# Other queues, another order and a longer spread for one pass over w_proj

### What is the reference?

```python
def layernorm(x): return (x - mean(x)) / sqrt(var(x) + 1e-5)

def ternarize(w):
    a = max(mean(abs(w)), 1e-5)
    return a * where(w > 0.7 * a, 1, where(w < -0.7 * a, -1, 0))

# x: [16, 2048, 2048], W: [4096, 2048], w_fc: [5120, 2048], w_proj: [2048, 5120]
g, v = split(layernorm(x) @ W.T + b)
hidden = scan over time of h[t] = sigmoid(g)[t] * h[t-1] + tanh(v)[t]
x = x + layernorm(hidden)
h = square(relu(layernorm(x) @ ternarize(w_fc).T))
out = x + layernorm(h @ ternarize(w_proj).T)
```

### Which lines change?

The slab loads of the w_proj pass and the stores of its result are begun by GpSimd instead of SyncE, and the stores of h by SyncE instead of GpSimd; the slab semaphores of that pass are new ones. In the ternary half a slab load comes ahead of the store in the list. The pass takes 0.85 of a step at each product step in its first half instead of 0.95, and 0.62 instead of 0.74 in its second, and may run into the first four blocks of the last chunk (i = 9 to 6); the first five loads of the ternary w_proj move from the head of that chunk to the end of block 5. The eight transposing loads for a next chunk stand at other product steps, over five blocks instead of four.

```diff
@@ -106,6 +106,7 @@
     {2: (10, 12), 3: (13, 14), 4: (15, 16), 5: (17, 18), 6: (19,)},
     {9: (12, 10), 8: (11, 8), 7: (9, 6), 6: (7, 4), 5: (5,)},
 )
+X3_AT = ((1, 2), (1, 4), (2, 6), (3, 2), (3, 4), (4, 6), (5, 2), (5, 4))
 WX_MADE = {2: (8, 9), 3: (10, 11), 4: (12, 13), 5: (14, 15), 6: (16, 17), 7: (18, 19), 8: (0, 1), 9: (2, 3)}
 PIECE = {(1, 1): 0, (1, 2): 1, (2, 2): 2, (2, 1): 3}
 OPERAND_OF = {1: 0, 2: 1, 4: 2, 7: 3, 5: 4, 6: 5, 3: 6}
@@ -221,9 +222,9 @@
         do("mean_sq")
         phase[0] = "tern"
         for n in range(2 * HT):
+            slab_ahead(n, 240)
             if n and n % 2 == 0:
                 do("pj_store", n // 2 - 1)
-            slab_ahead(n, 240)
             if n == 0:
                 do("pj_sign", 0)
             do("pj_tern", n)
@@ -526,7 +527,7 @@
                     back_slot(NA - 1, n)
                     if n < 5:
                         wr_in(0, 5 + n)
-                    prep_two(0.95)
+                    prep_two(0.85)
                     if n in (8, 9, 10, 13):
                         wx_make({8: 4, 9: 5, 10: 6, 13: 7}[n])
                     if n in (14, 15):
@@ -542,17 +543,13 @@
 
     for q in range(NF):
         end = q == NF - 1
-        if end:
-            drain(PREP2)
-            for m, c in ((3, 0), (3, 1), (1, 0), (1, 1), (5, 0)):
-                do("w7_in", m, c)
         order = list(range(NPL, HH // 2)) if not q else list(range(HH // 2))[::1 - 2 * (q % 2)]
         for i in order:
             for g in (2 * i, 2 * i + 1):
                 wr_used(q, g)
             for m in seven(q, i):
-                if not end:
-                    prep_two(0.95 if phase[0] == "abs" else 0.74)
+                if not end or i > 5:
+                    prep_two(0.85 if phase[0] == "abs" else 0.62)
                 if i == order[0]:
                     if m == 1:
                         do("t_make", q, 7)
@@ -564,8 +561,8 @@
                     elif m == 3:
                         do("t_make", q + 1, 6)
                 at = order.index(i)
-                if not end and 1 <= at <= 4 and m in (2, 3):
-                    do("x3_in", q + 1, 2 * (at - 1) + (m == 3))
+                if not end and (at, m) in X3_AT:
+                    do("x3_in", q + 1, X3_AT.index((at, m)))
                 if not q and i in WX_MADE:
                     if m == 5:
                         wx_make(WX_MADE[i][0])
@@ -575,6 +572,11 @@
                 wr_in(q, g)
             if end:
                 past = lambda g: [("seven", q, g, 4)]
+                if i == 6:
+                    drain(PREP2)
+                elif i == 5:
+                    for m, c in ((3, 0), (3, 1), (1, 0), (1, 1), (5, 0)):
+                        do("w7_in", m, c)
                 if i == 4:
                     slot_free += [(0, past(9)), (1, past(9))]
                     a_in(0, 1, 1)
@@ -726,7 +728,7 @@
 
 
         d_const, d_xin, d_xs, d_xh = sem("d_const"), sem("d_xin"), sems("d_xs", 3), sem("d_xh")
-        d_w, d_slab, d_turn = sems("d_w", NW), sems("d_slab", 3), sems("d_turn", 2)
+        d_w, d_slab, d_slab2, d_turn = sems("d_w", NW), sems("d_slab", 3), sems("d_slab_b", 3), sems("d_turn", 2)
         d_xr, d_x1, d_q, d_wr = sems("d_xr", 2), sems("d_x1", 2), sems("d_q", 3), sems("d_wr", NSL)
         d_ws, d_x3, d_hs, d_q7, d_w7 = sems("d_ws", 4), sems("d_x3", 4), sems("d_hs", NST), sems("d_q7", 2), sems("d_w7", 7)
         d_pc, d_xb, d_out = sems("d_pc", NPC), sems("d_xb", 2), sems("d_out", 2)
@@ -773,6 +775,11 @@
 
         def slab_of(m):
             return (NW_IN + m) % 3
+
+        def slab_landed(m):
+            if m < 160:
+                return d_slab[slab_of(m)], 16 * (m // 3 + 1)
+            return d_slab2[slab_of(m)], 16 * ((m - 160) // 3 + 1)
 
         def x3_landed(q, c):
             return d_x3[q % 2 * 2 + c - 1], 16 * TF // 2 * (q // 2 + 1)
@@ -838,7 +845,7 @@
                         if n >= NW:
                             p.wait_ge(*cast_sem(n - NW))
                         e.dma_start(out=stage[n % NW], in_=w_d[n // 4, n // 2 % 2, n % 2]).then_inc(d_w[n % NW], 16)
-                    elif what == "slab_in":
+                    elif what == "slab_in" and at[0] < 160:
                         m, = at
                         i, s, n = slab_of(m), m // 160, m % 80
                         if m < 3:
@@ -863,14 +870,18 @@
                         p.wait_ge(s_fc_tern, n + 1)
                         e.dma_start(out=wr_d[n // 4][:, PIECE[n // 2 % 2 + 1, n % 2 + 1], :],
                                     in_=qst[n % 3][:, :]).then_inc(d_q[n % 3], 16)
-                    elif what == "pj_store":
...
+                    elif what == "h_store":
+                        kind, q, a, r = at
+                        if kind == "fc":
+                            i = w.hst["fc", a, r]
+                            p.wait_ge(s_fin, 2 * w("fin", "fc", 2 * a + 1 + HH * (r - 1), 2))
+                        else:
+                            i = w.hst["seven", q, a, r]
+                            p.wait_ge(s_fin, 2 * w("fin", "seven", q, 2 * a + 1, (r, 2 if r == 1 else 1)))
+                            p.wait_ge(s_squared, w("squared", "seven", q, 2 * a + 1, (r, r)))
+                        ht = 2 * a + HH * (r - 1)
+                        e.dma_start(out=h_d[q * TF:(q + 1) * TF, :, ht * P:(ht + HG) * P].rearrange("a p c -> p a c"),
+                                    in_=hst[i][:, :, :, :].rearrange("p a s b -> p a (s b)")).then_inc(d_hs[i], 16)
                     elif what == "wr_in":
                         q, g = at
                         i = w.wr[g, q]
@@ -1431,7 +1442,7 @@
                         s, n = at
                         m = 160 * s + n
                         i = slab_of(m)
-                        p.wait_ge(d_slab[i], 16 * (m // 3 + 1))
+                        p.wait_ge(*slab_landed(m))
                         if s:
                             p.wait_ge(s_mean_sum, 1)
                         e.activation(out=slab[i][:, :], in_=slab[i][:, :], func=AF.Abs,
@@ -1443,7 +1454,7 @@
                     elif what == "fc_sign":
                         n, = at
                         m = 80 + n
-                        p.wait_ge(d_slab[slab_of(m)], 16 * (m // 3 + 1))
+                        p.wait_ge(*slab_landed(m))
                         if n < 3:
                             p.wait_ge(s_trans, w("trans", 0, TA - 1, NP - 1))
                         else:
@@ -1561,18 +1572,34 @@
...
-                    elif what == "h_store":
...
+                    elif what == "slab_in" and at[0] >= 160:
...
+                        else:
+                            p.wait_ge(s_pj_tern, m - 242)
+                        if i == 0 and m % 160 >= 80:
+                            p.wait_ge(s_mean_mm, s + 1)
+                        src = wpj_d[n // 40, n // 2 % HH, n % 2] if s else wfc_d[n // 4 + HH * (n // 2 % 2), n % 2]
+                        e.dma_start(out=slab[i][:, :], in_=src).then_inc(d_slab2[i], 16)
+                    elif what == "pj_store":
+                        u, = at
+                        k, c, g = u % 2, u // HH, u % HH
+                        p.wait_ge(s_pj_sum, 3 * (u + 1))
+                        e.dma_start(out=w7_d[0:2, :, c, g, :].rearrange("a p n -> p a n"),
+                                    in_=q4[k][:, 0::3, :]).then_inc(d_q7[k], 16)
+                        e.dma_start(out=w7_d[2:7, :, c, g, :].rearrange("a p n -> p a n"),
+                                    in_=q5[k][:, :, :]).then_inc(d_q7[k], 16)
```

More of the change, by code:

```diff
@@ L1563, in _ @@
                         e.dma_start(out=xh_d[k * TA + tt], in_=xn3[:, :]).then_inc(d_xh, 16)
-                    elif what == "h_store":
[L1565 to L1568, removed]
-                        else:
[L1570 to L1575, removed]
+                    elif what == "slab_in" and at[0] >= 160:
+                        m, = at
+                        i, s, n = slab_of(m), m // 160, m % 80
+                        if m < 3:
+                            p.wait_ge(s_wgate, DONE_W)
+                            p.wait_ge(s_wvalue, DONE_W)
+                            p.wait_ge(d_x1[1], 16)
+                            p.wait_ge(s_norm3, w("norm3", 0, 1))
+                        elif m < 83:
+                            p.wait_ge(s_abs, m - 2)
+                        elif m < 163:
+                            p.wait_ge(s_fc_tern, m - 82)
+                        elif m < 243:
+                            p.wait_ge(s_abs, m - 82)
+                        else:
+                            p.wait_ge(s_pj_tern, m - 242)
[11 more added lines that the diff above has]
+                                    in_=q5[k][:, :, :]).then_inc(d_q7[k], 16)
```

### What does the profiler show before the change?

How to read it: one execution, slowest core, us unless ns; L and a number is a source line. 1 busy time by engine, 2 the same in 40 slices (tenths; PEclk the granted TensorE clock), 3 DMA queues, 4 the chain that set the end, 5 groups by cost and what they waited for, 6 DMA issues and landing times.

```text
span 3051.4 us, 49251 instructions; the slowest of 8 cores (3019.7 to 3051.4 us)
## 1 busy us (share of the span) xinstructions
PE 2951.0 (97%) x17764; PEld 1759.0 (58%) x17764; DVE 1743.1 (57%) x2553; ACT 1172.6 (38%) x1851; POOL 277.1 (9%) x438
## 2 busy tenths in 40 slices
PE   6999999999999998998999799999999999999998
PEld 5888989898998643443443344444444444444443
DVE  3365566777777565646897653324444544554454
ACT  4445665555554455654544443331111111111111
POOL 0011111111111110000000000000000000000000
PEclk8889999999999999999999899999999999999999
DMA  9879988887888899789669735335323333333332
GB/s 285 248 231 279 285 289 246 262 244 241 255 269 218 272 269 277 220 233 255 199 195 257 229 104 191 119 110 202 118 99 108 126 121 96 116 123 119 104 113 78
DMA packets 297985, 595.37 MB, mean 195 GB/s; under 512 B 141328, under 2 KB 187536, under 8 KB 283664
## 3 DMA queue, kind: packets, MB, share of 16 engines
q1 hardware_dynamic: 263152, 432.81, 49.1%
q0 software_dynamic: 34592, 159.40, 14.0%
HBM read 397.62 MB, written 163.05 MB: 184 GB/s over the span
## 4 chain that ended last, share of the span: by engine, by line
PE 78%; DMA 8%; DVE 5%; SPq 4%; issue 3%; ACT 2%; POOL 0%; DVEq 0%; ACTq 0%; POOLq 0%
PE psA L1008 25%; PE psA L1094 16%; PE psB L1094 16%; PE psB L1077 9%; PE psA L1077 9%; DMA slab<-wpj 6%; SPq L914 3%; PE psB L1033 2%; DVE q L1221 1%; PE psA L1051 1%; DVE st L1105 1%; DVE q L1232 1%; DVE zb L1275 0%; SPq L860 0%; DVE st L1157 0%
## 5 line engine op out<-in xcount | busy, mean ns | idle before, releaser
L1008 PE MATMUL psA<-xnT,wt 128*128 128x256 bf16 x8192 | 939.2, 278 | 3.2 <-ACT xnT L1404 1.9
L1008 PEld LDWEIGHTS psA<-xnT,wt 128*128 128x128 bf16 x8192 | 815.2, 100 | 109.8 <-issue 4.3
L1094 PE MATMUL psA<-w,hs 128*128 128x512 fp8e4 x1600 | 351.2, 379 | 0.0
L1094 PE MATMUL psB<-w,hs 128*128 128x512 fp8e4 x1600 | 351.2, 379 | 0.0
L1149 DVE TENSOR_TENSOR_SCAN hTr<-gt,hTr 128x256 f32<-128x256 f32 x246 | 181.5, 742 | 281.5 <-ACT hTr L1419 276.6
L1077 PE MATMUL psB<-xq,wr 128*128 128x512 bf16 x1208 | 281.4, 383 | 24.5 <-ACT zb L1480 24.4
L1077 PE MATMUL psA<-xq,wr 128*128 128x512 bf16 x1224 | 281.6, 385 | 16.3 <-ACT zb L1480 16.3
L1094 PEld LDWEIGHTS psA<-w,hs 128*128 128x128 bf16 x1600 | 156.6, 98 | 188.8
L1094 PEld LDWEIGHTS psB<-w,hs 128*128 128x128 bf16 x1600 | 156.5, 98 | 188.8
L1414 ACT ACTIVATE gt<-psA,bT_sb 128x256 f32<-128x256 f32 x256 | 119.9, 468 | 302.4 <-PE psA L1008 293.7
L1077 PE MATMUL psB<-xt,wr 128*128 128x512 bf16 x992 | 226.4, 380 | 6.7 <-ACT zb L1480 5.1
(11 more groups left out here) (104 smaller groups left out, 3090.8 us busy)
## 6 DMA issues: line engine op xcount, KB each, us to landing
slab<-wfc SPq DMA_DIRECT2D x160, 512.0 KB, 6.6
slab<-wpj SPq DMA_DIRECT2D x160, 512.0 KB, 5.8
h_s<-hst POOLq DMA_DIRECT2D x80, 512.0 KB, 7.2
pc<-h_s SPq DMA_DIRECT2D x64, 640.0 KB, 5.0
xr<-x POOLq DMA_DIRECT2D x32, 1024.0 KB, 9.4
x_s<-xr POOLq DMA_DIRECT2D x32, 1024.0 KB, 7.4
xb<-x_s SPq DMA_DIRECT2D x64, 512.0 KB, 4.7
out<-xb POOLq DMA_DIRECT2D x62, 512.0 KB, 3.2
```

The source lines that it names most:

```text
L1008: mm = e.matmul(bank[:, role * CHA:(role + 1) * CHA], wt[:, j, role, ct * P:(ct + 1) * P], xnT[k % 2][:, ct, :], start=(ct == 0), stop=(ct ...
L1094: mm = e.matmul(bank, rows[:, ht, :], w7[m, c][:, ht, :], start=(ht == 0), stop=(ht == HH - 1))
```

### How fast was the old version?

| | before |
|---|---|
| median of 3 runs | 3047.27 us (3043.64 to 3061.86) |
| the profiled execution's own time | 3052.98 us |
| its span, slowest core (core 5) | 3051.4 us (all cores 3019.7 to 3051.4) |
| TensorE busy | 2951.0 us (97%) |
| VectorE busy | 1743.1 us (57%) |
| ScalarE busy | 1172.6 us (38%) |
| GpSimd busy | 277.1 us (9%) |
| DMA moved | 595.37 MB, mean 195 GB/s |
| slab loads of w_proj | 160 of 512 KB on SyncE's queue, median 5.8 us to landing |
| stores of h | 80 of 512 KB on GpSimd's queue, median 7.2 us to landing |

### What was expected?

The prediction took TensorE to bound the kernel, losing time mostly in waits for ScalarE. From 3047 us it took off 43 us of regained time and added 2 us for the last chunk: 3006 us, range 2985 to 3042.

### What happened to the run time?

New time over old: 0.9963, so close to no change.

| | before | changed |
|---|---|---|
| median of 20 runs | 3051.43 us | 3043.43 us |
| the profiled execution's span, slowest core | 3051.4 us (core 5) | 3031.1 us (core 7) |
| spans of all eight cores | 3019.7 to 3051.4 us | 2996.7 to 3031.1 us |

The ratio of the changed kernel to the one before is 0.9963, 95% interval 0.9945 to 0.9982. That is a gain of about 11 us (3051 x 0.0037), where 41 had been forecast. In some executions, of either kernel, the cores of one die, or of both, run at a lower granted clock and take longer; the medians include them, the ratios do not. The changed kernel's profiled execution, at 3032.57 us, is one of its quicker ones.

A forecast was written before the change was run, and what follows sets the result against it.

The forecast's parts named there:

- TensorE bounds the kernel, and stands for ScalarE, which stands for the pass: From 1200 to 1900, TensorE misses 284 instructions, about 61 us, some 46 idle, mostly waiting for ScalarE, which stood for slabs.
- The slabs come late because their queue also issues the transposing loads; taking them away gives the time back: Transposing loads take the slabs' queue a median 6.1 us each; removing this and the sums' wait counted into about 43 us.
- The queue stood 185.3 us for the sums ahead of the next load: The slabs' queue waits for the pass's sums before storing them, ahead of the next load; counted into about 43 us.
- The pass is thinned by 11 to 16%: The pass over w_proj, beside TensorE's work, is thinned by 11 to 16%; no size of its own, within about 43 us.
- What remains is contention, a quarter to a third of 61 us: DMA share 0.82 and 0.79 in the first two windows stays in bytes, so only two thirds to three quarters is gained.
- The last chunk takes the rest of the pass for 2 us: Work moved into the last chunk finds a DMA share of 0.39 and ScalarE a third busy; 2 us charged.
- The other side: slabs land later on GpSimd's queue: Late slabs, or stores of h behind transposes, add 34 us to ScalarE's waits: 3064 us; slower by over 1%, chance 0.09.

### Why was the prediction wrong?

The main cause of the outcome: the change consists of a gain of 1.6% and a loss of 1.3% that nearly cancel. Its plan (the rates, the spread, the order of load and store, the places of the transposing loads) alone, on the old queues, ran at 0.9837 of the time before, about 50 us less. Its queue swap (slabs and stores of the w_proj pass to GpSimd, stores of h to SyncE) alone, on the old plan, ran at 1.0116, about 35 us more; on the new plan the swap takes 0.9837 to 0.9963, about 38 us. The swap's loss needs the transposing loads: with those made plain the changed kernel ran at 0.9758, and with the swap also taken back at 0.9815. What marks it is the landing: wherever the slab loads are on the other queue than the transposing loads, these landed in a mean of 15.9 to 17.4 us, and wherever both share one, in 9.9 to 12.1 us.

Point by point:

- *TensorE bounds the kernel, and stands for ScalarE, which stands for the pass.* Right. TensorE's mean waits for ScalarE put the runs in the order of their times: 14.9 us for the plan alone (0.9837), 28.0 for the rates alone (0.9897), 34.1 for the change, 41.5 for the order alone (0.9982), 47.5 before, 74.9 for the swap alone (1.0116).
- *The slabs come late because their queue also issues the transposing loads; taking them away gives the time back.* This is the step that failed, in its sign: it was counted into a gain of about 43 us, and the swap that takes them away cost 35 to 38 us. In one queue a slab load waits for the issue of a transposing load (median 6.1 us). From two queues the slab is issued at once and both get slow: transposing loads landed in 15.9 us instead of 10.3, the slowest slab of a core in a mean of 22.8 us instead of 15.0. The longest single wait of TensorE grew with it, from at most 8.5 us before to 14.4, 14.8 and 15.3 us on three of the cores, although ScalarE's waits for slabs and for the stores of the pass became shorter in total (a mean of 197.6 us before, 129.6 now). The Trainium skill, in "DMA: Bandwidth & Descriptors", section "Queues, rings and completion order", says that a DMA engine takes turns, packet by packet, between the queues that have work for it. By that rule a slab on a second queue is mixed with the transposing load instead of following it. The traces agree in the landing, 15.9 us against 10.3; no run here shows the turns themselves.
- *The queue stood 185.3 us for the sums ahead of the next load.* It did, but only 0.2% hung on it (0.9982 with the load put ahead of the store and nothing else changed, and the interval holds 1). Nor does the change take the loads away from this wait: the stores moved to GpSimd's queue with them, which stood 116.7 us for the sums on the slowest core. With the order alone turned round, ScalarE's wait for slabs fell from a mean of 141.1 us to 41.6, and a mean of 69.2 us of waiting for the stores came in its place. So the length of a wait in a queue was no measure of what its removal would bring.
- *The pass is thinned by 11 to 16%.* This had only a clause, and was the main part of the gain: the lower rates and the spread into the last chunk alone ran at 0.9897, about 31 us.
- *What remains is contention, a quarter to a third of 61 us.* The kind was right and the size was not: from 1200 to 1900, 163 instructions were still missing on the slowest core and 280 on core 2, about 35 and 60 us, where 15 to 20 had been left. The size was taken from the DMA share before the change as if the share would stay; the swap itself raised it (0.82 to 0.90 from 1200 to 1500, and on one core 1.09 from 1100 to 1250, against 0.96 on that core with the plan alone; from 1100 to 2000 the mean of the cores was 0.72 with the plan alone and 0.79 in the changed kernel).
- *The last chunk takes the rest of the pass for 2 us.* Right for the changed kernel. The pass ends at about 1870, so the stretch to look at is 1800 to 1900: there TensorE starts 465 instructions on the slowest core, as many as before, and 456 on core 2, about 2 us less work (with the plan alone the slowest core has 444, about 5 us less).
- *The other side: slabs land later on GpSimd's queue.* Near the cause. On the old plan the swap alone did just this: ScalarE's waits for slabs in the ternary half grew from a mean of 141.1 us to 174.9, and the kernel by about 35 us, twice what had been put on it. In the changed kernel the median landing barely moved (5.8 to 6.2 us) and the tail did. The stores of h behind transposing loads, its second half, landed no later after their issue (7.3 us before, 5.9 after), and no engine waited for a buffer of theirs. The swap had been read as a removal of waits only, which left this side too small a chance.

Left open: how the loss divides between the two halves of the swap (slabs to GpSimd, stores of h to SyncE), since each half alone makes a new wait of its own and ran slower than the whole, at 1.0267 and 1.0032; whether a second queue other than GpSimd's would do the same; and what the places of the transposing loads bring by themselves. Rates and order multiply to 0.9897 x 0.9982 = 0.9879, and the plan has 0.9837, so 0.4% is for the places and for the parts together, within the intervals.

### What carries over to other kernels?

A queue that issues two streams of loads also spaces them. Before splitting it, ask what happens when both run at once: here, at a DMA share of 0.82 that became 0.90, the wait at issue came back as a longer time to landing, and the split made the kernel 1.2 to 1.3% slower. With plain loads in place of the transposing ones it cost nothing. When a change has several parts, price each by the wait of the engine that bounds the kernel, and ask of each wait that goes which one then ends last; here a lower rate of the side work was worth more than the order or the queues.

### What did the runs show of the hardware?

A transposing load of 512 KB is dear in two ways that its bytes do not show. Its issue takes a median of 6 to 13 us on SyncE's queue, by core and run, where a plain load of the same bytes took a median of 0.58 us on core 0 (changed kernel with plain loads). And the DMA engines moved less beside it, on that core from 1100 to 1250: 253 GB/s at a share of 1.09, against 278 GB/s at 0.87 with plain loads in its place. With the slab loads on the other queue both land later: the transposing loads in 15.9 us instead of 10.3, the slowest slab of a core in 22.8 us instead of 15.0.
